# Eight-core image tower: scan inputs of units 4 and 5 formed ahead of the sums, the product with C in halves for every unit, 1+e on ScalarE, B by a transposing product

### What does this kernel compute?

```python
def _selective_scan(u, dt, A, B, C, D):          # d = 384 channels, n = 16 states, l = 64 tokens
    def step(h, inp):
        u_t, dt_t, B_t, C_t = inp
        dA = jnp.exp(dt_t[..., None] * A)
        h = h * dA + dt_t[..., None] * B_t[:, None, :] * u_t[..., None]
        y = jnp.einsum('bdn,bn->bd', h, C_t)
        return (h, y)
    ...
    return y + u * D[None, :, None]

def _one_direction(xz, conv_w, conv_b, x_proj_w, dt_w, dt_b, A_log, D):
    ...
    xc = jax.nn.silu(_causal_depthwise_conv(xin, conv_w, conv_b))
    x_dbl = jnp.einsum('bdl,cd->bcl', xc, x_proj_w)
    dt_r = x_dbl[:, :DT_RANK]
    Bm = x_dbl[:, DT_RANK:DT_RANK + D_STATE]
    Cm = x_dbl[:, DT_RANK + D_STATE:]
    dt = jax.nn.softplus(jnp.einsum('brl,dr->bdl', dt_r, dt_w) + dt_b[None, :, None])
    A = -jnp.exp(A_log)
    y = _selective_scan(xc, dt, A, Bm, Cm, D)
    return y * jax.nn.silu(z)
```

### Which lines change?

- `form_inputs(4)` moves ahead of `sum_states(1)`, and `form_inputs(5)` ahead of `sum_states(2)`, in TensorE's list.
- GpSimd multiplies units 1 to 3 by C in two halves each, with a signal after each half; `sum_states` waits for them half by half.
- 1+e of softplus, two operations on 128 x 192, goes from VectorE to ScalarE, behind each exp.
- B by token is the transpose of the already copied rows of `dtr`, two products with columns of the identity, in place of six for each direction. The bias product of direction 1 moves ahead of `dt_raw(0)`; two `keep_warm` products come ahead of `dt_raw(1)`, and the one ahead of `transpose_dtu(0)` becomes three.

```diff
@@ -392,10 +392,10 @@
                                        exp_a[:, d, c, states].unsqueeze(2).to_broadcast([128, HALF_STATES, TOK - 1]),
                                        ALU.mult).then_inc(m_exps_p, 1)
 
-            def times_c(u, part=None):
+            def times_c(u, part):
                 pool.wait_ge(m_call[u // CT], 16)
-                pool.wait_ge(m_scan, scans_done(u, 1 if part is None else part))
-                states = slice(0, STATE) if part is None else slice(part * HALF_STATES, (part + 1) * HALF_STATES)
+                pool.wait_ge(m_scan, scans_done(u, part))
+                states = slice(part * HALF_STATES, (part + 1) * HALF_STATES)
                 to = state[u % STATES_KEPT][:, states]
                 pool.tensor_tensor(to, to, c_all[u // CT][:, states], ALU.mult).then_inc(m_cp, 1)
 
@@ -417,7 +417,8 @@
             times_c(0, 1)
             b_diagonal(1)
             for u in range(1, 4):
-                times_c(u)
+                times_c(u, 0)
+                times_c(u, 1)
             times_c(4, 0)
             times_c(5, 0)
             ln_rstd(4)
@@ -521,6 +522,10 @@
                 act.wait_ge(m_sabs, d + 1)
                 act.activation(sp_e[d], sp_a[:, d], ACT.Exp, scale=-1.0).then_inc(m_sexp, 1)
 
+            def softplus_one_plus(d):
+                act.wait_ge(m_sexp, d + 1)
+                act.activation(sp_w[:, d], sp_e[d], ACT.Identity, bias=W["ones"][:, 0:1]).then_inc(m_sw, 1)
+
             def softplus_ln(d):
                 act.wait_ge(m_sw, d + 1)
                 act.activation(sp_l[:, d], sp_w[:, d], ACT.Ln).then_inc(m_ln, 1)
@@ -556,11 +561,15 @@
 
             softplus_abs(0)
             softplus_exp(0)
+            act.wait_ge(loaded["ones"], 16)
+            softplus_one_plus(0)
             act.wait_ge(loaded["m_a"], 16)
             act.activation(exp_a[:], W["m_a"][:], ACT.Exp).then_inc(m_ea, 1)
             softplus_ln(0)
             softplus_abs(1)
             softplus_exp(1)
+            softplus_one_plus(1)
+            act.wait_ge(m_btc, 1)
             act.wait_ge(m_bc, 2)
             copy(bt[:, 1], PS[:, B_BANKS[1], 0:HALF_STATES]).then_inc(m_btc, 1)
             act.wait_ge(m_ea, 1)
@@ -791,10 +800,6 @@
                 dve.wait_ge(m_bc, d + 1)
                 dve.tensor_copy(bt[:, d], PS[:, B_BANKS[d], 0:HALF_STATES]).then_inc(m_btc, 1)
 
-            def one_plus(d):
-                dve.wait_ge(m_sexp, d + 1)
-                dve.tensor_scalar(sp_w[:, d], sp_e[d], 1.0, None, ALU.add).then_inc(m_sw, 1)
-
             def rounding(d):
                 dve.wait_ge(m_sw, d + 1)
                 dve.scalar_tensor_tensor(sp_c[:, d], sp_w[:, d], 1.0, sp_e[d], ALU.subtract, ALU.subtract).then_inc(m_round, 1)
@@ -853,13 +858,11 @@
             dt_rank_copy(0)
             dt_rank_copy(1)
             bt_copy(0)
-            one_plus(0)
             rounding(0)
             positive_part(0)
             dt(0)
             dtu(0)
             exponents(0)
-            one_plus(1)
             rounding(1)
             positive_part(1)
             scan(0, 0)
@@ -1193,13 +1196,11 @@
 
             def b_columns(d):
 
-                silu_done(pe, d)
                 pe.wait_ge(m_dtrc, d + 1)
                 for s in range(2):
-                    for c in range(CT):
-                        at = RANK + s * HALF_STATES
-                        mm = pe.matmul(PS[half(s), B_BANKS[d], 0:HALF_STATES], xc[:, d, c], W["m_xp"][:, d, c, at:at + HALF_STATES],
-                                       start=(c == 0), stop=(c == CT - 1))
+                    at = RANK + s * HALF_STATES
+                    mm = pe.matmul(PS[half(s), B_BANKS[d], 0:HALF_STATES], dtr[0:XP, d], ident[0:XP, at:at + HALF_STATES],
+                                   start=True, stop=True)
                 mm.then_inc(m_bc, 1)
 
             def dt_raw(d):
@@ -1210,11 +1211,12 @@
                 mm.then_inc(m_raw, 1)
 
             dt_rank(0)
+            pe.wait_ge(s_twice, 3)
+            channel_bias(sp_raw[1], W["m_dtb"][:, 1])
             dt_raw(0)
             dt_rank(1)
             b_columns(0)
-            pe.wait_ge(s_twice, 3)
-            channel_bias(sp_raw[1], W["m_dtb"][:, 1])
+            keep_warm(2, bank=0)
             dt_raw(1)
             b_columns(1)
 
@@ -1272,16 +1274,16 @@
                 d, c = u // CT, u % CT
                 for n in range(0, STATE, SUMMED):
                     if n == 0:
-                        pe.wait_ge(m_cp, 1 if u == 0 else u + 2)
-                    elif n == HALF_STATES and u == 0:
-                        pe.wait_ge(m_cp, 2)
-                    elif n == HALF_STATES and u in IN_HALVES[1:]:
-                        pe.wait_ge(m_cvx, IN_HALVES.index(u))
+                        pe.wait_ge(m_cp, 2 * min(u, 4) + max(u - 4, 0) + 1)
+                    elif n == HALF_STATES and u < 4:
+                        pe.wait_ge(m_cp, 2 * u + 2)
+                    elif n == HALF_STATES:
+                        pe.wait_ge(m_cvx, u - 3)
                     mm = pe.matmul(sum_at(c), ident[:], in_order(state[u % STATES_KEPT][:, n:n + SUMMED], d), start=False,
                                    stop=(n == STATE - SUMMED and d == 1), skip_group_check=True)
                 mm.then_inc(m_y, 1)
 
-            keep_warm(1, bank=0)
+            keep_warm(3, bank=0)
             transpose_dtu(0)
             form_inputs(0)
             transpose_dtu(1)
@@ -1291,11 +1293,11 @@
             form_inputs(2)
             sum_states(0)
             form_inputs(3)
+            form_inputs(4)
             sum_states(1)
-            form_inputs(4)
             start_sums(CT - 1, CT)
+            form_inputs(5)
             sum_states(2)
-            form_inputs(5)
             for u in range(3, UNITS):
                 sum_states(u)
             pe.wait_ge(loaded["m_out"], 16)
```

### What did one profiled run look like?

The page is one execution under the profiler, slowest core; times in us unless marked ns, Lnnn a source line. Parts: engine busy times, 40 slices in busy tenths (PEclk is TensorE's granted clock), DMA queues, the critical chain, the costliest instruction groups (busy, mean ns, idle before and its releaser), DMA issues.

```text
span 111.9 us, 2283 instructions; the slowest of 8 cores (109.7 to 111.9 us)
## 1 busy us (share of the span) xinstructions
PE 99.0 (89%) x909; PEld 69.2 (62%) x909; DVE 57.4 (51%) x155; ACT 42.0 (38%) x120; POOL 25.3 (23%) x34
## 2 busy tenths in 40 slices
PE   6968999788899998989969999787988899999980
PEld 6956375674588897834626778454876333388760
DVE  0005148355835272869999869653826147442211
ACT  5000034520799038557999900002370022331100
POOL 5000101010000103374999943040102030000000
PEclk9999999999999999958999999999999999999999
DMA  2999999999999600522999999993000000000000
GB/s 75 162 288 291 324 339 319 338 317 343 318 345 319 274 12 4 114 81 95 198 283 300 310 293 323 346 432 144 0 0 0 6 0 3 0 0 6 0 0 18
DMA packets 4002, 19.64 MB, mean 176 GB/s; under 512 B 492, under 2 KB 1164, under 8 KB 2712
## 3 DMA queue, kind: packets, MB, share of 16 engines
q1 hardware_dynamic: 3992, 19.50, 55.5%
HBM read 19.44 MB, written 0.06 MB: 174 GB/s over the span
## 4 chain that ended last, share of the span: by engine, by line
PE 68%; DVE 13%; DMA 6%; issue 4%; ACT 4%; POOL 2%; SPq 0%; DVEq 0%; POOLq 0%
PE PS L981 8%; PE PS L1280 8%; PE PS L1385 7%; DMA w_embed<-in_embed 6%; PE PS L1362 5%; PE PS L1251 4%; PE PS L1031 4%; PE PS L1375 3%; PE PS L1365 3%; POOL w_embed L400 2%; DVE w_embed L842 2%; PE PS L1036 2%; PE PS L1140 2%; PE PS L1179 2%; PE PS L1209 1%
## 5 line engine op out<-in xcount | busy, mean ns | idle before, releaser
L981 PE MATMUL PS<-w_embed 128*128 128x128 f32 x96 | 16.0, 298 | 1.6 <-DVE h L663 0.4
L981 PEld LDWEIGHTS PS<-w_embed 128*128 128x128 f32 x96 | 12.9, 190 | 4.5 <-issue 1.3
L364 POOL TENSOR_TENSOR rstd<-variance_eps,neg_half 64x1 f32<-64x1 f32 x6 | 3.5, 595 | 35.3 <-DVE variance_eps L627 35.3
L1385 PE MATMUL PS<-w_m_down,w_m_up 128*64 128x192 f32 x96 | 8.5, 329 | 0.0
L1251 PE MATMUL PS<-w_a_qk,moe_hidden 64*128 64x512 f32 x24 | 7.7, 724 | 0.4 <-ACT moe_hidden L445 0.4
L1385 PEld LDWEIGHTS PS<-w_m_down,w_m_up 128*64 128x64 f32 x96 | 6.6, 137 | 1.3 <-issue 0.5
L981 PE MATMUL PS<-warm_zeros 128*128 128x128 f32 x28 | 6.2, 421 | 1.0 <-POOL euler L355 1.0
L981 PEld LDWEIGHTS PS<-warm_zeros 128*128 128x128 f32 x28 | 6.0, 330 | 1.0 <-POOL euler L355 1.0
L601 ACT ACTIVATE w_a_qk<-PS 128x768 f32<-128x768 f32 x4 | 3.2, 808 | 8.4 <-PE PS L1365 8.4
L1362 PE MATMUL PS<-w_m_up,xT 128*64 128x384 f32 x32 | 6.0, 499 | 0.4 <-DVE xT L632 0.4
L543 ACT ACTIVATE w_a_v<-moe_hiddenT,ssm_neg_a 128x63 f32<-128x63 f32 x24 | 6.0, 335 | 0.0
(11 more groups left out here) (234 smaller groups left out, 193.5 us busy)
## 6 DMA issues: line engine op xcount, KB each, us to landing
w_m_down<-in_m_down SPq DMA_DIRECT2D x5, 1152.0 KB, 19.3
w_m_up<-in_m_up SPq DMA_DIRECT2D x4, 1152.0 KB, 19.1
w_m_up<-in_m_up SPq DMA_DIRECT2D x1, 1296.0 KB, 15.5
w_m_up<-ssm_c_scratch SPq DMA_DIRECT2D x2, 512.0 KB, 5.4
w_attn<-in_attn SPq DMA_DIRECT2D x1, 864.0 KB, 21.7
w_embed<-in_embed SPq DMA_DIRECT2D x1, 768.0 KB, 6.9
w_a_qk<-in_a_qk SPq DMA_DIRECT2D x1, 768.0 KB, 8.8
w_a_v<-in_a_v SPq DMA_DIRECT2D x1, 576.0 KB, 11.0
```

Of the source, the lines that this page charges most:

```text
L364: pool.tensor_tensor(rstd[lo, n:n + 1], var_eps[lo, n:n + 1], neg_half[lo], ALU.pow).then_inc(s_rstd, 1)
L981: pe.matmul(PS[:, bank, 256:384], operand, operand, start=True, stop=True)
L1385: mm = pe.matmul(PS[half(c), 6, 0:DIM], hidT1[p % 2][:, j, c], down1[p][:, c, j], start=(p == 0 and j == 0), stop=(p == EPAIRS - 1 and j = ...
```

### How long did it take before?

| | |
|---|---|
| time of the kernel, median of 3 runs | 113.11 us (112.94 to 116.81) |
| the profiled execution's own time | 113.94 us |
| its span on the slowest core (core 5) | 111.9 us |
| spans of the eight cores | 110.3, 110.6, 111.6, 109.8, 109.9, 111.9, 110.6, 109.7 us |
| mean granted TensorE clock of the cores | 0.985, 0.995, 0.985, 1.000, 0.996, 0.985, 1.000, 1.000 |
| busy on core 5: TensorE, VectorE, ScalarE, GpSimd | 99.0, 57.4, 42.0, 25.3 us |
| the scan part on core 5 | first `dt_rank` product at 42.2 us, scans from 50.1 us, last sum done at 70.3 us |

### What did the forecast say?

The prediction took TensorE to bound the scan part from the sums of unit 1 on. From 113.1 us it took 1.1 for the scan and 0.5 for the clock, giving 111.5 us, range 110.2 to 112.8.

### Faster or slower?

New time over old: 0.992, so faster.

The changed kernel took 112.18 us in the median of 21 runs against 113.37 us for the kernel before, measured beside it. The ratio is 0.992, with a 95% interval of 0.989 to 0.994: faster by 0.9 us (0.6 to 1.2), and not by the 1.6 us that were forecast.

What follows compares the result with a forecast made beforehand.

Steps and rivals of the forecast that it cites:

- the term for the scan: From the sums of unit 1 on: inputs 4 and 5 fill TensorE's wait for GpSimd's product, taking 1.1 us off the path.
- halves cost GpSimd something: GpSimd's products with C in the scan: with halves it pays six starts where it paid three; no separate time given.
- "almost nothing" ahead of the first scan: Ahead of the first scan: VectorE loses 0.35 us of 1+e, but transposes wait for B's second copy; almost no gain expected.
- half a microsecond from the clock: At the first scan inputs: extra warming products have an even chance to prevent a 0.95 us clock loss, about 0.5 us mean.
- The other side: Before the first scan: less TensorE work lowers clocks, and GpSimd's halves undo the order's gain; 113.6 us. Over 2% slower: 0.03.

### Why was the prediction right in direction and too large?

**The cause of the 0.9 us.** Before the change TensorE stood still for 1.62 us (core 7, clock 1.000) until GpSimd had multiplied all of unit 1 by C. The changed order forms the scan input of unit 4 in that wait. With the order alone on the kernel before, the stretch from the first scan to the last fold of the sums over the states fell from 20.27 to 19.33 us, and the kernel was faster by a ratio of 0.991 (0.987 to 0.995), as much as with the whole change (0.992, 0.989 to 0.994). With the halves of the product with C alone the stretch fell to 19.55, and with both to 19.10: the halves add 0.2 us to the order, not their own 0.72, since both fill the same wait. Of the 1.14 us that the change wins there, it loses 0.27 us again ahead of the first scan.

**Right, its size partly by luck: the term for the scan.** The prediction took 1.1 us off the path there: the inputs of units 4 and 5 fill TensorE's wait, one of them costs 1.13 us, and ScalarE's decays are VectorE's next limit. It measured 1.14 us, and VectorE's wait ahead of unit 5 is now 0.18 us for the decays. But in the trace only the input of unit 4 stands in that wait; that of unit 5 comes behind the sums of unit 1. With the order alone the wait shrank by 0.87 us, from 1.62 to 0.75, and the stretch by 0.94; the last 0.2 us came from the halves. And what limits the stretch after the change is neither TensorE nor the decays but GpSimd: the chain of work that ended last on core 7 lies on its products with C from 54.4 to 63.8 us. That halves cost GpSimd something was right too: units 1 to 3 take 2.80 + 5.41 = 8.21 us in halves and took 2.64 + 5.13 = 7.77 whole.

**Wrong: "almost nothing" ahead of the first scan.** There the change lost 0.27 us: on core 7 the first scan began 7.21 us after the first `dt_rank` product, and 6.94 before. The prediction had seen that the copy of B for direction 1 would stand behind 1+e on ScalarE and that the transposes wait for it, but set the delay equal to what the shorter work ahead would win, without working out either. 1+e took 0.42 us on ScalarE (it had been 0.35 on VectorE), and the abs at the head of that chain began only 0.12 us earlier (3.81 against 3.93 us after the first `dt_rank` product), as two of the new warming products stand ahead of the product that it waits for: 0.42 - 0.12 = 0.30, and the transposes came 0.31 us later. The prediction had counted these products at no cost. In the changed kernel with the warming products of before, on the one core of its trace whose clock stayed up, the first scan began only 0.06 us later than in the kernel before: without the products the balance was nearly right, and they took 0.2 us. With the copy of B moved in front of 1+e, and nothing else altered, the first scan began 0.37 us earlier than in the changed kernel. The Trainium skill, in ScalarE: Activation LUTs, section What ACT_TABLE_LOAD costs, gives an operation with a bias operand a fixed part of about 280 ns and 0.833 ns for each column; that would be 0.44 us for 192 columns, an estimate from the page, and the measured 0.42 agrees.

**Wrong in size: half a microsecond from the clock.** The mechanism is there. With the warming products put back to the old number in the changed kernel, the clock fell on 42 of 80 cores (their mean granted clock in a run was under 0.993), the first scan inputs took 2.08 us on six of eight cores of the trace, and the median was 114.32 us. With the new ones it fell on 6 of 168, and the inputs took 1.13 us on all eight cores of the trace; that set of runs was another one, but with the copy of B moved in front, which ran beside the kernel with the old warming, it was 1 of 40. But most of that is a repair of the change's own harm and no gain over the kernel before, which had lower clocks on only 50 of 312 cores. The prediction counted the full 0.95 us of one trace, in which the slowest core happened to be one of three whose clock fell, and gave it a chance of one half. Two things cut it down. First, a fall costs the kernel only as far as it makes that core the last: in two sets of compared runs the kernel before averaged 113.27 us each, and 112.78 and 112.92 us in the six and five of them where no core's clock fell, so the falls cost it 0.35 to 0.49 us in all. Second, the changed kernel still averaged 112.34 us against 112.14 without falls. The gain from the clock was thus 0.15 to 0.3 us, an estimate from these averages, about what the loss ahead of the scan took back. On cores whose clock stayed up the span fell by 0.84 us on average (110.22 to 109.38). With the clock's share that makes 1.0 to 1.1 us, inside the measured 0.6 to 1.2, where the prediction added up 1.1, nothing and 0.5 to 1.6 us. The kernel before with the new order and the halves and none of the change ahead of the scan fits this: its ratio of 0.993 (0.988 to 0.997) can't be told from that of the whole change.

**The other side.** The way to a slower kernel that the prediction named, falling clocks ahead of the first scan, was real: it is what the run with the old warming showed. Its reason was not. With the old, larger product for B restored as well the clock still fell on 13 of 32 cores, so the removed products were not it. What TensorE did before the clock fell was to wait, 0.77 us for the late copy of B with the new product and 0.39 us with the old one, where the kernel before did not wait at all. That the wait makes the clock fall is not shown: one core waited 0.77 us and kept its clock, and three cores of the kernel before lost it at the same place without that wait. Whether 1+e ahead of the copy of B or the bias product moved forward brings the falls was not separated. The Trainium skill, in TensorE: Matmul & The Clock Gate, Part 1, says that the clock depends on how busy the engine has lately been and that a repeated run of one kernel can meet it at another point. The cores here agree: with one program the inputs took 1.13 us on some and 2.08 us on others.

**Left open.** In the 21 runs of the changed kernel a core showed a mean clock near 0.984 in five; such cores took 111.0 to 111.5 us, about 1.9 us more than the others' mean of 109.4. None of them was in a profiled run, so where their clock fell is not known. It need not have been at the first scan inputs: in the trace of the kernel before with order and halves alone, core 4 had a mean clock of 0.985 from a fall between 5 and 15 us, its first scan inputs took 1.13 us, and its span was 110.9 us, 1.8 us above the average of the cores whose clock stayed up.

### What carries over to other kernels?

When an engine's list puts ready work behind work that has to wait, move the ready work in front; two changes that fill the same wait do not add up, and one may be enough. Before an operation goes to another engine, look at what stands behind it in that engine's list: here a 0.17 us copy that gated TensorE was pushed back, and moving the copy in front gave back 0.37 us. Weigh a clock fall that one trace shows by how often, and on which cores, many runs have it.

### What did the runs show of the hardware that was not expected?

- With the old warming TensorE waited 0.77 us ahead of the first transposes, and on six of the eight cores of that trace the scan inputs behind them took 2.08 us at a granted clock of 0.50. With four more small warming products, at a price of 0.2 us, they took 1.13 us on all eight.
- GpSimd and VectorE delay each other when both work on two SBUF operands, and in these rows the one that starts second takes longer. In the kernel before (core 7) GpSimd's half product took 1.26 us with no such operation of VectorE beside it, and 1.56 us where it began 0.23 us behind VectorE's product with C, which kept its 0.67 us:

```profile
61.68 1.26 POOL L400 TENSOR_TENSOR moe_relu<-moe_relu,w_m_up 128x512 f32<-128x512 f32 x1
...
64.12 0.67 DVE L851 TENSOR_TENSOR moe_relu<-moe_relu,w_m_up 128x512 f32<-128x512 f32 x1
...
64.35 1.56 POOL L400 TENSOR_TENSOR w_a_wo<-w_a_wo,w_m_up 128x512 f32<-128x512 f32 x1 [1.41 <-DVE w_a_wo L842]
```

In the changed kernel VectorE's product began while GpSimd's half of 62.50 still ran: that half took 1.27 us and VectorE's product 0.88. GpSimd's next half (63.73) began while that product ran and took 1.72 us. VectorE's last product, past GpSimd's, took 0.69 us. The two rows of VectorE in the changed kernel, core 7:

```profile
63.43 0.88 DVE L856 TENSOR_TENSOR moe_relu<-moe_relu,w_m_up 128x512 f32<-128x512 f32 x1
...
65.55 0.69 DVE L856 TENSOR_TENSOR w_a_wo<-w_a_wo,w_m_up 128x512 f32<-128x512 f32 x1
```

The Trainium skill, in GPSIMD Engine Reference, section Specifications, says that GpSimd shares its SBUF interfaces with VectorE and contends with VectorE's instructions of two SBUF inputs; the trace agrees, and the numbers are these.
